# A transformer layer on eight cores: how the query and key projections are laid out, where a sum lives, and where filler matmuls stand

**Trace summary.** One profiled execution on the slowest core, in us unless ns is written; L12 is line 12 of the kernel. 1 busy time (PEld: TensorE's weight loads), 2 busy tenths in 40 slices (PEclk: granted clock), 3 DMA queues, 4 the chain that ended last, 5 costly groups with the idle time before them and its releaser, 6 DMA issues.

```text
span 99.4 us, 2534 instructions; the slowest of 8 cores (96.4 to 99.4 us)
## 1 busy us (share of the span) xinstructions
PE 85.7 (86%) x992; PEld 62.6 (63%) x992; DVE 60.2 (61%) x138; ACT 45.8 (46%) x84; POOL 33.6 (34%) x80
## 2 busy tenths in 40 slices
PE   0867999969999999999969989999999768768970
PEld 0326868636676667676649758878766557647960
DVE  5657359395907487866965158963517569959400
ACT  7613585564547043547344543289575611231011
POOL 7441063118863711352103811335351275000000
PEclk9999999999755899999999999999999999999999
DMA  1770000000000000000000000000000000000000
GB/s 46 165 226 11 0 0 0 0 7 0 0 0 0 7 0 0 0 13 0 0 0 7 3 7 0 26 7 0 7 0 0 0 0 7 0 26 0 26 0 26
DMA packets 1563, 1.53 MB, mean 15 GB/s; under 512 B 144, under 2 KB 1424, under 8 KB 1552
## 3 DMA queue, kind: packets, MB, share of 16 engines
q1 hardware_dynamic: 1552, 1.38, 5.3%
HBM read 1.11 MB, written 0.26 MB: 14 GB/s over the span
## 4 chain that ended last, share of the span: by engine, by line
PE 79%; DVE 6%; ACT 5%; DMA 4%; issue 2%; SPq 1%
PE ps L766 15%; PE ps L869 11%; PE ps L699 9%; PE ps L784 7%; PE ps L733 6%; PE ps L907 5%; PE ps L741 5%; PE ps L720 5%; DMA xs<-x 4%; PE ps L926 3%; ACT pt L550 2%; DVE negmax L647 2%; PE ps L792 1%; PE ps L936 1%; PE ps L879 1%
## 5 line engine op out<-in xcount | busy, mean ns | idle before, releaser
L647 DVE TENSOR_REDUCE negmax<-ps 128x2 f32<-128x1024 f32 (+3 forms) x24 | 24.3, 1043 | 11.5 <-PE ps L720 11.4
L766 PE MATMUL ps<-identb 128*128 128x256 bf16 (+1 forms) x119 | 20.0, 297 | 9.7 <-POOL maskt L467 2.8
L550 ACT ACTIVATE pt<-ps 128x1024 f32<-128x1024 f32 (+2 forms) x24 | 20.6, 881 | 14.4 <-PE ps L741 14.4
L766 PEld LDWEIGHTS ps<-identb 128*128 128x128 bf16 x119 | 10.5, 100 | 16.4 <-POOL maskt L467 2.8
L869 PE MATMUL ps<-pt,vaug 128*32 128x128 f32 x320 | 11.9, 290 | 0.1
L869 PEld LDWEIGHTS ps<-pt,vaug 128*32 128x32 f32 x320 | 8.5, 114 | 2.8 <-issue 1.8
L784 PE MATMUL ps<-xnT,w 128*128 128x256 f32 x32 | 7.5, 382 | 0.6 <-ACT xnT L506 0.6
L741 PEld LDWEIGHTS ps<-stk 32*128 32x128 f32 x160 | 7.7, 200 | 0.2
L741 PE MATMUL ps<-stk 32*128 32x128 f32 x160 | 7.7, 270 | 0.0
L733 PE MATMUL ps<-shT,sel 4*128 4x256 f32 (+3 forms) x64 | 7.4, 411 | 0.0
L784 PEld LDWEIGHTS ps<-xnT,w 128*128 128x128 f32 x32 | 5.9, 190 | 1.5 <-ACT xnT L506 0.8
(11 more groups left out here) (128 smaller groups left out, 140.9 us busy)
## 6 DMA issues: line engine op xcount, KB each, us to landing
wraw<-w_ffn SPq DMA_DIRECT2D x1, 576.0 KB, 5.5
xs<-x SPq DMA_DIRECT2D x2, 128.0 KB, 3.5
wa<-w_attn SPq DMA_DIRECT2D x2, 128.0 KB, 3.8
out<-ys SPq DMA_DIRECT2D x4, 64.0 KB, 1.5
```

Source lines behind the costliest of these rows:

```text
L550: nc.scalar.activation(pt[:, slot(i, g0), 2 * ap:2 * ap + 2, 0:w], ps[:, b0:b1 + 1:b1 - b0, 0:w], ACT.Exp, scale=SCALE).then_inc(e_done, 1)
L647: nc.vector.tensor_reduce(negmax[:, i, 2 * ap:2 * ap + 2, g0:g0 + n], ps[:, b0:b1 + 1:b1 - b0, 0:n * w].rearrange("p b (n w) -> p b n w", ...
L766: nc.tensor.matmul(dst, identb[:, :], identb[:, :].unsqueeze(1).to_broadcast([P, width // P, P]), start=first, stop=True, skip_group_check ...
```

**Old kernel.**

- time, median of 3 runs: 101.51 us (101.45 to 102.28)
- profiled execution: 101.22 us
- its span, slowest core (6): 99.4 us; the others 96.4 to 98.8 us
- PE busy: 85.7 us (86% of the span), 992 matmul records
- of it filler (L766): 20.0 us, 119 records
- of it PV (L869): 11.9 us, 320 records
- of it projections (L784): 7.5 us, 32 records
- DVE busy: 60.2 us (61%), 24.3 of it row maxima (L647)
- ACT busy: 45.8 us (46%), 20.6 of it exponentials (L550)
- POOL busy: 33.6 us (34%)
- chain that ended last: PE 79%, DVE 6%, ACT 5%, DMA 4%
- granted TensorE clock: 1.000 on seven cores, 0.966 on core 6

**Task.**

```python
def attn(x, Wq, Wk, Wv, Wo):                 # D = 128, 16 heads of 8
    q, k, v = (split_heads(einsum('oi,bsi->bso', W, x)) for W in (Wq, Wk, Wv))
    score = einsum('bhnd,bhmd->bhnm', q, k) / sqrt(8)
    attn = softmax(where(causal, score, -inf))
    return einsum('oi,bsi->bso', Wo, merge_heads(attn @ v))

def ffn(x, w_gate, w_up, w_down):            # 352 hidden features
    # fp4_linear: both operands quantised to FP4 in blocks of 16, then multiplied
    h = silu(fp4_linear(x, w_gate)) * fp4_linear(x, w_up)
    return fp4_linear(h, w_down)

x = x + attn(layernorm(x), Wq, Wk, Wv, Wo)   # x: (8, 512, 128), fp32
x = x + ffn(layernorm(x), w_gate, w_up, w_down)
```

**Patch.** Queries and keys are projected once for each half and side (PQ), each head on 8 rows, with the weights as loaded; the fourfold copies of the weights (WX) are gone. ScalarE rounds the projection to its high part (HI), VectorE subtracts that for the low part (LW), and both are placed on the rows of the four row groups by matmuls with 0/1 matrices (RP), four row groups at a time; GpSimd writes these matrices (ZR, PL). Each group of heads is then drained with both sides at once (LO), four drains a half. The step that adds x and the output projection is split: the x part (OA) and, for DN, both earlier parts (DA) are steps of their own, and tile 3 keeps its sum in the bank of OP until DN adds to it (KEPT). The tanh or silu (SI) waits for the gate product only. Filler is issued 66 times at 256 columns in place of 110, still 9 times at 512, and may stand ahead of more kinds of steps. The order of all lists and the banks are new.

```diff
+KEPT = (3,)
-        "B.9.512 XT0.0 PR.0.0.1 PR.0.1.1 PR.0.1.0 XT0.1 RE.0.0.1 V.0 RE.0.1.1 PR.0.0.0 RE.0.1.0 S4.1.2 RE.0.0.0 V.1 "
-        "PR.1.0.0 PR.1.1.0 PR.1.1.1 PR.1.0.1 RE.1.0.0 S4.1.0 RE.1.1.0 T.1.1 RE.1.1.1 RE.1.0.1 B.5.256 E.1.1.2 S4.3.0 "
...
-        "U.0 PV.3.2 B.3.256 XT.2 PV.3.0 G.2 U.2 OT.3 B.7.256 ONT.3 B.8.256 OP.3 B.15.256 HT.0 B.3.256 DN.0 XT.3 "
-        "B.1.256 G.3 U.3 HT.2 B.6.256 DN.2 B.22.256 HT.3 B.5.256 DN.3 ",
+        "B.9.512 XT0.0 PQ.0.0 PQ.0.1 XT0.1 V.0 PQ.1.0 V.1 RP4.0 PQ.1.1 B.1.256 S4.1.0 B.3.256 S4.0.2 S4.1.2 B.6.256 "
+        "T.0.1 B.1.256 S4.0.0 B.2.256 E.0.0.2 B.1.256 E.0.1.2 RP4.1 PV.0.3 PV.0.2 T.0.0 S4.2.0 B.5.256 E.0.0.0 E.0.1.0 "
...
+        "PV.3.1 G.2 U.2 PV.3.2 HT.1 DA.0 OT.3 OA.3 DN.1 ONT.3 HT.0 OP.3 DN.0 DA.2 B.13.256 XT.3 G.3 U.3 HT.2 DN.2 "
+        "B.16.256 HT.3 DN.3 ",
@@ ScalarE
-                if name == "WX":
-                    side, = at
-                    act.wait_ge(wqk_loaded, 16)
-                    drain(*fourfold(side)).then_inc(w4_ready[side], 1)
...
-                    f, side, gp = at
-                    b, = banks("PR", *at)
-                    act.wait_ge(projected, number("pe", "PR", *at))
-                    drain(high[:, f, side, 2 * gp:2 * gp + 2, :], ps[:, b, :].rearrange("p (g n) -> p g n", g=2)).then_inc(high_ready, 1)
+                    f, side = at
+                    b, = banks("PQ", *at)
+                    act.wait_ge(projected, number("pe", "PQ", *at))
+                    drain(qk[:, 0, f, side, :], ps[:, b, 0:HS]).then_inc(high_ready, 1)
...
-                    act.wait_ge(chain[i], done("up", i))
+                    act.wait_ge(chain[i], done("gate", i))
@@ VectorE
+                elif name == "LW":
+                    f, side = at
+                    b, = banks("PQ", *at)
+                    dve.wait_ge(high_ready, number("act", "HI", *at))
+                    nc.vector.tensor_tensor(qk[:, 1, f, side, :], ps[:, b, 0:HS], qk[:, 0, f, side, :], ALU.subtract).then_inc(rest_ready, 1)
@@ TensorE
-                elif name == "PR":
...
-                    for gl in range(2):
-                        g = 2 * gp + gl
-                        last = nc.tensor.matmul(ps[:, b, HS * gl:HS * (gl + 1)], w4[:, side, g, :], xnT[:, HS * f:HS * (f + 1)],
-                                                start=(gl == 0), stop=False, skip_group_check=True)
-                    last.then_inc(projected, 1)
-                elif name == "RE":
...
-                    nc.tensor.matmul(ps[:, b, :], less_high[:, side, :], high[:, f, side, 2 * gp:2 * gp + 2, :].rearrange("p g n -> p (g n)"),
-                                     start=False, stop=True, skip_group_check=True).then_inc(split, 1)
+                elif name == "PQ":
...
+                    nc.tensor.matmul(ps[:, b, 0:HS], wa[:, side, :], xnT[:, HS * f:HS * (f + 1)], start=True, stop=True).then_inc(projected, 1)
+                elif name in ("RP", "RP4"):
...
+                    pe.wait_ge(rest_ready, max(number("dve", "LW", f, side) for side in range(SIDES)))
+                    for side in range(SIDES):
+                        for part in range(2):
+                            for g, b in groups:
+                                last = nc.tensor.matmul(ps[:, b, HS * side:HS * (side + 1)], spreads[VW * g:VW * (g + 1), side, part, :],
+                                                        qk[VW * g:VW * (g + 1), part, f, side, :],
+                                                        start=(side == 0 and part == 0), stop=(part == 1), skip_group_check=True)
+                                if side and part:
+                                    last.then_inc(placed, 1)
...
+                elif name == "DA":
...
+                    nc.tensor.matmul(ps[:, b, 0:D], ident[:, :], xs[:, i, :], start=True, stop=False, skip_group_check=True)
+                    nc.tensor.matmul(ps[:, b, 0:D], onT[:, i, :], wa[:, 3, :], start=False, stop=False, skip_group_check=True)
                 elif name == "DN":
                     i, = at
-                    b, = banks(name, i)
-                    claim(pe, name, *at)
-                    nc.tensor.matmul(ps[:, b, 0:D], ident[:, :], xs[:, i, :], start=True, stop=False)
-                    nc.tensor.matmul(ps[:, b, 0:D], onT[:, i, :], wa[:, 3, :], start=False, stop=False)
+                    b, = banks("OP" if i in KEPT else name, i)
                     pe.wait_ge(chain[i], done("hq_drained", i))
```

More of the change, by code:

```diff
@@ L192, in layer @@
         wa = sb("wa", [P, 4, D])
-        w4 = sb("w4", [P, SIDES, NG, P])
         wraw = sb("wraw", [P, 3 * FP])
@@ L197, in layer @@
         power, zero = sb("power", [P, NT]), sb("zero", [P, 1])
-        row, rowbits = sb("row", [P, 1], I32), sb("rowbits", [P, 4], I32)
-        low = sb("low", [P, 4])
-        less_high = sb("less_high", [P, SIDES, P], F32R)
+        row, rowbits = sb("row", [P, 1], I32), sb("rowbits", [P, 2], I32)
+        column, columns = sb("column", [P, VW], I32), sb("columns", [P, VW])
+        low, same = sb("low", [P, 2]), sb("same", [P, VW])
+        spreads = sb("spreads", [P, SIDES, 2, P], F32R)
         sel = sb("sel", [P, 2, P], F32R)
@@ L210, in layer @@
         xnT = sb("xnT", [P, S])
-        high = sb("high", [P, HALVES, SIDES, NG, HS], F32R)
+        qk = sb("qk", [P, 2, HALVES, SIDES, HS], F32R)
         stk = sb("stk", [P, SIDES, NG, S], F32R)
@@ L241, in layer @@
         wqk_loaded, wvo_loaded, wf_loaded = sem("wqk_loaded"), sem("wvo_loaded"), sem("wf_loaded")
-        w4_ready = [sem(f"w4_ready{side}") for side in range(SIDES)]
         power_set, zeroed, consts, v_zeroed, shift_zeroed, hq_zeroed = (
@@ L246, in layer @@
         row_set, bits_set, low_set, sel_set = sem("row_set"), sem("bits_set"), sem("low_set"), sem("sel_set")
-        v_ones, less_high_set = sem("v_ones"), sem("less_high_set")
+        same_set, spreads_zeroed, spreads_set = sem("same_set"), sem("spreads_zeroed"), sem("spreads_set")
+        v_ones = sem("v_ones")
         ln_stats, ln_moments, ln_eps, ln_rstd, xn_ready = (sem(f"ln_{n}") for n in ("stats", "moments", "eps", "rstd", "ready"))
         xnT_turned, xnT_ready = sem("xnT_turned"), sem("xnT_ready")
-        projected, high_ready, split = sem("projected"), sem("high_ready"), sem("split")
-        stacked = {(f, side, gp): sem(f"stacked{f}{side}{gp}") for f in range(HALVES) for side in range(SIDES) for gp in range(2)}
+        projected, high_ready, rest_ready, placed = sem("projected"), sem("high_ready"), sem("rest_ready"), sem("placed")
+        stacked = {(f, g): sem(f"stacked{f}{g}") for f in range(HALVES) for g in range(NG)}
         v_projected, v_ready = sem("v_projected"), sem("v_ready")
@@ L286, in emptied @@
                 return xnT_ready, number("act", "XD0", *at)
-            if name == "PR":
+            if name == "PQ":
+                return rest_ready, number("dve", "LW", *at)
+            if name == "RP":
                 return stacked[at], 1
@@ L301, in emptied @@
             if name == "OP":
-                return chain[at[0]], done("y_centred", *at)
+                return chain[at[0]], done("y_drained" if at[0] in KEPT else "y_centred", *at)
             if name == "XT":
@@ L334, in spread, with stack @@
             return ap.unsqueeze(2).to_broadcast([P, n // BLK, BLK])
[L336 to L343, removed]
+        def stack(f, g):
+            b, = banks("RP", f, g)
+            return stk[:, :, g, HS * f:HS * (f + 1)], ps[:, b, :].rearrange("p (s n) -> p s n", s=SIDES)
         def shift_step(engine, eng, i, gh):
@@ L353, in shift_step, with placings @@
             eng.tensor_tensor(pairs[:, :, :, 1], source, pairs[:, :, :, 0], ALU.subtract).then_inc(shift_ready[i, gh], 1)
+        def placings(f, g):
+            out = []
+            for n, at in steps("pe"):
+                if n == "RP4":
+                    out += [(at[0], k) for k in range(NG)]
+                elif n == "RP":
+                    out += [(at[0], 2 * at[1] + k) for k in range(2)]
+            return out.index((f, g)) + 1
         def of_half(f, half):
@@ L457, in _ @@
             nc.gpsimd.iota(row[:, :], pattern=[[0, 1]], base=0, channel_multiplier=1).then_inc(row_set, 1)
+            nc.gpsimd.iota(column[:, :], pattern=[[1, VW]], base=0, channel_multiplier=0).then_inc(row_set, 1)
             nc.gpsimd.memset(power[:, :], -0.5).then_inc(power_set, 1)
@@ L482, in _ @@
                             nc.gpsimd.memset(of_half(f, half)[:, :, :, DH:DH + 1], 1.0).then_inc(v_ones, 1)
+                elif name == "ZR":
+                    nc.gpsimd.memset(spreads[:, :, :, :].bitcast(F32), 0.0).then_inc(spreads_zeroed, 1)
+                elif name == "PL":
+                    side, part = at
+                    pool.wait_ge(spreads_zeroed, 1)
+                    pool.wait_ge(same_set, 1)
+                    to = spreads[:, side, part, :].rearrange("p (a s t d) -> p a s t d", s=2, t=2, d=DH)
```

(117 more changed lines are left out.)

**Outcome.** The kernel after takes 89.76 us (median of 4 runs, 89.67 to 89.96), beside 101.9 us for the kernel before in the same comparison (median of 4 runs).

What follows compares the result with a forecast made beforehand. The prediction took TensorE to set the pace where the change acts, between 8.2 and 21 us. Its terms, 4.9 - 1.0 + 1.0 + 0.7 = 5.6 us off 101.5, gave 95.9 us, range 93.2 to 99.4.

Steps and rivals of the forecast that it cites:

- Step 1: Between 8.2 and 21 us: 24 projection records and eight corrections fewer, 32 placing matmuls more; TensorE loses 4.9 us.
- Step 2: Around the first scores: VectorE's subtraction and four drains after the placing, new in series, give back 1.0 us in waits.
- Step 3: At the end: kept sum and no filler before the last product 1.0 us, less filler before hqT is drained 0.7 us.
- The strongest way to the other side: From the scores on, TensorE waits more, its clock halves, scores double in price: 103 us; chance of over 1% slower 0.09.

**Why the prediction was half right.**

The forecast was 95.9 us (93.2 to 99.4); measured were 89.76 us. The direction and the first cause were right. The size of the gain was off by a factor of two (5.6 us forecast, 12.1 us measured), and the largest part of the miss lies in the last stretch, most of which the forecast put at nothing.

**The main cause.** The gain has two shown parts. The larger: each query and key projection is made once instead of four times. With the four projections of the kernel after issued four times over, it took 95.2 us instead of 89.76 us, 5.4 us; on cores with a full clock 5.15 us of the 10.45 us that such a core gained. The second: the filler of the kernel before did not run in the waits, it ran behind them. With the same filler and the same matmuls, and only other PSUM banks for ten of the last steps, the kernel before came down on cores with a full clock from 96.7 to 94.4 us; with a new order of those steps as well, to 93.6 us.

**Step 1, projections and corrections against placing, 4.9 us off TensorE: right, slightly low.** The 24 projection records fewer were put at 5.3 us; issued again in the kernel after they cost 5.15 us. The eight corrections held 1.8 us (0.23 us each), and the placing that replaces them costs 1.5 us, so about 5.5 us went. Mis-sized was the placing matmul: put at 0.07 us each after the score matmuls of the same shape, 2.2 us in all, it measured 0.046 us (16 in 0.74 us). Priced by the old correction (512 columns in 0.23 us) one of 256 columns alone would be an estimated 0.115 us; on four row groups at a time the sixteen ran 2.5 times as fast as that. The Trainium skill gives 3.07 times for four row tiles at 512 columns (TensorE: Matmul & The Clock Gate, Measured speedup vs the span model); the trace, at 256, shows somewhat less.

**Step 2, 1.0 us given back in new waits: wrong in sign.** Ahead of the first scores TensorE's idle time did grow, from 3.5 to 4.2 us. From there to the last attention product it fell, from 3.2 to 1.9 us, though TensorE had less work to cover the other engines with. Gone are 1.0 us of waiting for the drain of placed query and key rows and 1.4 us for exponentials; new are waits of 0.9 us for a row maximum and 0.5 us for a drain. In sum TensorE's idle time up to the last attention product fell by 0.6 us, where the forecast had it grow by 1.0 us. That the order of the new lists did it is read from the traces, no run took it apart. A core came to the end of its attention 6.2 us earlier, 1.0 us more than the projections account for.

**Step 3, 1.7 us at the end: the step that failed, by 2.9 us.** The forecast found filler in the way at two places, ahead of tile 3's last transposes (0.7 us) and ahead of its last product (1.0 us). Both were right to name: before, VectorE had finished 1.1 us before the filler ahead of the last transposes was over (93.14 against 94.22 us on the slowest core), and after, neither place holds filler past its wait. The term that failed is one the forecast did not have: it put the rest of the filler in that stretch at nothing, without a reason. In the 23 us behind the last attention product of before all 4.5 us of TensorE's waits are waits of filler matmuls, whose bank the awaited step still held, and the 67 of them at 0.12 us, 8 us in all, come behind the waits instead of inside them. The kernel after has 29, none of which waits, and is 4.6 us shorter there. In the kernel before, free banks alone gave 2.3 us, and the order, with five filler matmuls fewer, 0.8 us. The remaining 1.5 us were not isolated; the changes left for them are the 33 filler matmuls fewer that the kernel after has beyond that, the kept sum, the parts of the last sums made early, the transposes and last product of tile 1, which moved behind the last attention product, and those of tile 0, which moved up into waits where before had filler.

**The strongest way to the other side, less filler lets the granted clock fall: a true danger that met the other kernel.** With the filler of the last stretch of before cut from 67 to 29 and nothing else, the kernel gained nothing, 105.77 against 102.1 us: one of 32 core spans had the full clock, twenty were at 0.98 and seven below 0.96. With the order changed as well, TensorE waited 3.83 us for the quantised input of the last tile, and then the granted clock was 0.54 for ten microseconds. The kernel after has those 29 and keeps its clock: its longest wait in that stretch is 0.86 us on the core read here, and none of its 32 core spans was below 0.989, while of the kernel before, beside the experiments, 43 of 168 were below 0.96 and took 99.8 to 114.0 us, where the median at full clock was 96.7 us. Since the slowest core is the time, the steadier clock is part of the 12.1 us; full-clock cores gained 10.45 us. In the profiled runs the slowest core of before was 2.7 us above the full-clock 96.7 us (99.4 us at a granted clock of 0.966), that of after 1.75 us above its 86.25 us, at full clock. Why the kernel after keeps the clock, whether by real work in its waits, by filler inside them or by shorter waits, stays open.

**What to carry to other kernels.**

Filler is a step like any other: look at which line the profile books the idle time to. If that is the filler's own, it runs behind the wait and can lengthen the path; give it a bank or buffer that is free. Do not take it out before it is known what holds the clock. And when an engine sets the pace over most of a kernel, work taken off it can reach the end nearly in full even where the first milestone behind it hardly moves: the first scores came 0.6 us earlier, as later work had moved in front of them, and the end, by the projections alone, over 5 us. How much arrives depends on the waits around it: in the kernel before, 4.2 us taken off the projections brought 3.3 us.

**What the runs showed of the hardware.**

Some of VectorE's operations on data in SBUF stretch while GpSimd works. In the kernel after, core 3, h_binade of 352 columns:

```profile
65.47 1.05 DVE L369 TENSOR_SCALAR h_binade<-h_quotient 128x352 int32<-128x352 int32 x1 [0.90 <-POOL h_quotient L367]
66.56 0.83 DVE L371 TENSOR_SCALAR h_binade<-h_binade 128x352 f32<-128x352 f32 x1
```

and GpSimd at that time:

```profile
65.40 0.93 POOL L377 TENSOR_TENSOR h_quotient<-h_binade,h_sum 128x352 f32<-128x352 f32 x1
66.40 0.79 POOL L381 TENSOR_TENSOR hq<-h_quotient,h_scale 128x352 f32<-128x352 f32 x1
```

The same operations take 0.34 us each where GpSimd is idle (at 62.80 and 63.17 us). The Trainium skill states that a tensor_scalar in a mode that uses both port pairs and a GpSimd operation shut each other out, whichever comes first holding the ports for its whole instruction (SBUF — State Buffer, Who interferes with whom); the trace fits that: each of the two starts just after a GpSimd operation has begun and ends 0.2 us after it. Not every operation stretches: a TENSOR_REDUCE of 352 columns in SBUF took 0.52 us both beside a GpSimd operation (at 67.96 us) and without one (at 77.91 us). The two stretched lines are part of the chain that ended last on this core, so moving work to GpSimd has a price there.

Some cores stay at half rate at the start while their clock row says 1.00. In the kernel after the first two projections took 2.05 us on core 0 and 2.04 us on core 7, but 1.10 us on the other six, with a granted clock of 1.00 in the records for that stretch; cores 0 and 7 ended at 88.0 and 87.8 us, the others at 85.9 to 86.3 us. The kernel before has it too: its first twelve projection records took 4.43 us on core 0 (98.8 us) and 2.83 us on core 3 (96.9 us). In the other three runs of the kernel after two to four cores ended at 87.6 to 88.2 us, at a full clock by their record, and set its time; that they started so too is not shown, as only one run was traced.
